# Second attention: the next image's values behind heads 11 and 15, its turned rows at slot 12 in two buffers

## The chip, the cores and the metric

The kernel runs on one core of a Trainium2 chip. Its engines are TensorE (PE in the profile, with its weight loads as PEld), VectorE (DVE), ScalarE (ACT), GpSimd (POOL) and SyncE (SP, which here only issues DMAs). Each runs its own list of instructions in order and they meet in semaphores. The metric is the device time of one execution in microseconds.

## What is computed

The program is two transformer layers on 8 images of 256 tokens with a class token ahead of them (257 rows, 256 wide). The part that the change touches is the attention of the second layer: sixteen heads, and beside them a sparse attention that keeps the 51 largest weights of every row.

```python
def _L1_attn_ref(src, ...):
    B, S, D, H, R, DFF = (4, 256, 256, 16, 64, 1024)   # S is 257 and B is 8 here
    q, k, v = jnp.split(src @ in_proj_w.T + in_proj_b, 3, axis=-1)     # then split into heads
    scores = jnp.einsum('bhqd,bhkd->bhqk', q, k) / math.sqrt(dh)
    ctx = jnp.einsum('bhqk,bhkd->bhqd', jax.nn.softmax(scores, axis=-1), v)
    dense_output = ctx @ out_proj_w.T + out_proj_b
    Q, K, V = src @ Qp_w.T + Qp_b, src @ Kp_w.T + Kp_b, src @ Vp_w.T + Vp_b
    aw = jax.nn.softmax(jnp.einsum('bqr,bkr->bqk', Q, K) / math.sqrt(R), axis=-1)
    topv, topi = jax.lax.top_k(aw, kk)                  # kk = 51
    sparse_attn = ...                                   # the kept weights, brought to sum 1
    fused = sig * dense_output + (1.0 - sig) * jnp.einsum('bqk,bkd->bqd', sparse_attn, V)
    x = _layernorm(src + fused, ln1_g, ln1_b)
```

## The kernel before

`fused_attention` works off the eight images in eight bodies, u = 0 to 7. Body 0 stands alone, bodies 1 to 4 are two turns of a hardware loop of two bodies each (`staged`), bodies 5 to 7 stand alone. A body finishes image u and prepares image u+1, and reads the rows of u+2; `p` is the half of a double buffer. The order on every engine is written out by hand, as a `body` for each.

On PE a body has 18 slots. Slots 0 to 13 hold the turned scores of image u (`turned_scores`, sixteen heads), each of which ScalarE turns into weights (`probs(u, j)`); four `quad`s (slots 4, 7, 10, 14) multiply four heads' weights with the values and wait for the four `probs`. Slot 0 projects the queries and keys of u+1 (`projected`), from the turned rows `xT`. Slots 10 to 17 hold the heads of u+1, two in a slot (`head_scores`), of which VectorE takes the maxima (`head_max`), and PE may be one head ahead of it. Between these stand the small steps: `class_query` (slot 8), the values of u+1 (`values`, two tiles, slots 8 and 9), its class weights, turned (`turn_class_probs`, 11), the turning of the kept sparse weights (`turn_weights`, 13, and `turn_class_weights`, 15), of the maxima (`turn_maxima`, 16 and 1), and of the rows of u+2 (`turn_rows`, 17). All of these go through one PSUM bank, `FB`, so each of them waits until ScalarE or VectorE has taken what the one before it left there. That order of the bank is what most of the changed waits say.

The scores of a head need the queries and keys as strips of a high and a low part. VectorE splits off the high part (`high_queries`, the tile `fa_qhl`), GpSimd makes the low part (`low_parts`), SyncE writes both to memory (`strips_out`) and reads them back in another layout (`strips_in`: two loads to `fa_qs`, four to `fa_ks`). Behind these in SyncE's list stands `class_values`: 16 KB, the class row of u+1, into `fa_vcb`. GpSimd makes `vblk` of it (`class_values` there). All of SyncE's DMAs go through one queue.

GpSimd's list for a body is: `base`, `low_parts`, `class_blocks`, `shared_context`, `share_weights(u, 0)`, `class_values(u+1)`, `share_weights(u, 1)`, `deviations(u+2)`, `routed_rows(u+3)` (four gathers), `low_maxima` twice. `deviations` makes scale and shift of the layer norm for the rows of u+2 and raises `norm_ready`; ScalarE's `rows(u+2)` waits for that, normalises the two tiles into `xn`, PE turns them, and ScalarE copies them into `xT` (`turned_rows`). VectorE's list has the fourteen rounds of the top 51 (`keep`, seven for each of two tiles), the mixing of image u+2's rows (`mix`), the class maximum, the additions for the values (`values`), sixteen head maxima and the reciprocal of the shares (`shares`).

Of the kernel before, what the change touches and what calls it, by code (L numbers as in the profile page):

```python
# [1548 lines left out]
def fused_attention(nc, mem, w, d, loads, sem, sb, pb):  # L1549
# [21 lines left out]
    xnc = sb("fa_xnc", [P, SEQ])  # L1571
    xTc = sb("fa_xTc", [P, KC, BATCH])
    xT = sb("fa_xT", [P, KC, TOK])
# [13 lines left out]
    vcb = sb("fa_vcb", [NH, 2, SEQ])  # L1587
# [8 lines left out]
    eT = sb("fa_eT", [P, 8, 2 * SEQ])  # L1596
    e0T = sb("fa_e0T", [P, 2, TOK])
# [73 lines left out]
    with nc.Block() as block:  # L1671
        @block.sync
        def _(sp):
# [3 lines left out]
            def class_values(u, p):  # L1677
                if not isinstance(u, int) or u:
                    sp.wait_ge(z["vblk_ready"], u)
                sp.dma_start(vcb[:, p, :], class_row(u)[:, 0:SEQ].broadcast_to([NH, SEQ])).then_inc(z["vc_in"], 16)  # L1680
# [85 lines left out]
            def body(u, p, more):  # L1766
# [5 lines left out]
                if more:  # L1772
# [6 lines left out]
                    values_out(u + 1, 1 - p)  # L1779
# [8 lines left out]
                shares_in(u)  # L1788

# [21 lines left out]
        def _(pool):  # L1811
# [86 lines left out]
            def class_values(u, p):  # L1898
# [3 lines left out]
                g.tensor_tensor(vblk[0:NH, p, :, 0:DH], vcb[:, p, :].rearrange("k (h d) -> k h d", h=NH),  # L1902
# [20 lines left out]
            def body(u, p, first, more, two, three):  # L1923
# [37 lines left out]
        def _(act):  # L1961
# [119 lines left out]
            def body(u, p, first, more, two, three):  # L2081
# [34 lines left out]
                probs(u, 14)  # L2116
                probs(u, 15)
                turned_weights(u)
                take_quad(u, p, 3)
                if two:  # L2120
                    rows(u + 2)
                if more:
                    sparse_probs(u + 1)
                turned_class_weights(u)
                if more:
                    turned_maxima(u + 1, 0)
                if two:
                    turned_rows(u + 2)
# [6 lines left out]
            turned_rows(0)  # L2135
# [12 lines left out]
            turned_rows(1)  # L2148
# [3 lines left out]
        def _(dve):  # L2152
# [277 lines left out]
        def _(pe):  # L2430
            mm = nc.tensor.matmul

            def turn_rows(u):
                pe.wait_ge(z["xn_ready"], u + 1)
                if not isinstance(u, int) or u:
                    pe.wait_ge(z["mt_taken"], 2 * u - 1)
# [6 lines left out]
            def projected(u, j, name):  # L2443
# [18 lines left out]
            def values(u, t):  # L2462
                if t == 0 and isinstance(u, int) and u == 0:
                    pe.wait_ge(z["x_taken"], 1)
                elif t == 0 and isinstance(u, int) and u == 1:
                    pe.wait_ge(z["e0_ready"], 2)
                elif t == 0:
                    pe.wait_ge(z["z_added"], u - 1)
# [3 lines left out]
                for k in range(KC):  # L2472
                    last = mm(ps[:, FB, :], xT[:, k, 1 + t * P:1 + (t + 1) * P], w["v"][:, k, :], start=(k == 0),
# [47 lines left out]
            def turn_maxima(u, k, more):  # L2521
# [950 lines left out]
```

## Time and profile before

| | us |
|---|---|
| median of the runs | 1258.26 |
| lowest and highest of the 3 runs | 1256.66, 1259.25 |
| the profiled execution | 1252.4 |
| span of its trace, first to last instruction | 1250.6 |
| second attention, turned head 0 of image 0 to the seventh body's split | 536.5 to 821.1 |

The trace counts from the first instruction. A row of a timeline gives the start, the time, the engine, the line of the kernel and what it writes and reads; in square brackets stand the idle time of the engine ahead of it and what ended that. Matmuls of float32 count twice. In the second attention PE works through its slots with few gaps up to the heads of the next image; the heads are paced by VectorE's maxima.

### The profile page before, as it was taken

The numbers are of one execution on the slowest core, as the hardware profiler recorded it, in microseconds if no ns is written. First come the engines' busy times: TensorE is split into PE (matmuls) and PEld (weight loads), VectorE is DVE, ScalarE is ACT, GpSimd is POOL, SyncE is SP. The second block draws the span as 40 slices with busy tenths as digits, with TensorE's granted clock in tenths as the row PEclk, the third lists the DMA queues.
The fourth block names the chain that finished last, engine by engine and source line by source line (L and its number), as shares of the span: only waits on it lengthen the run. The fifth ranks groups of instructions, "written<-read, shape, count | busy, mean of one in ns | idle before, by whom it ended". The sixth has DMA issues, their size and how long they took to land. (4 is left out here: it accounts for less than half of the span.)

```text
span 1250.6 us, 21868 instructions
## 1 busy us (share of the span) xinstructions
PE 1014.0 (81%) x6656; PEld 742.0 (59%) x6656; DVE 783.1 (63%) x1865; ACT 382.5 (31%) x943; POOL 466.2 (37%) x576
## 2 busy tenths in 40 slices
PE   0166889789999974478898888898879997788887
PEld 0155777486777752256565565565469996465555
DVE  7975666554222227276776777767607775688885
ACT  0242333112222221144334334343224451222221
POOL 4972010154000005214323324121137774476665
PEclk9978999859999996688988989998789998899999
DMA  9903500033121211652562652562050000000000
GB/s 316 344 5 124 214 0 1 23 121 115 61 62 59 60 39 48 105 111 65 111 120 58 115 117 70 94 121 95 23 162 0 0 0 1 1 9 17 8 17 18
DMA packets 66590, 94.85 MB, mean 76 GB/s; under 512 B 9176, under 2 KB 58792, under 8 KB 65232
## 3 DMA queue, kind: packets, MB, share of 16 engines
q1 hardware_dynamic: 63312, 85.48, 25.9%
q0 software_dynamic: 3200, 8.43, 2.1%
q8 instruction: 37, 0.61, 0.2%
q14 instruction: 41, 0.34, 0.1%
HBM read 53.28 MB, written 40.34 MB: 75 GB/s over the span
## 5 line engine op out<-in xcount | busy, mean ns | idle before, releaser
L1505 PE MATMUL ex_ps<-we_raw,ex_xT 128*128 x320 | 117.9, 492 | 0.0
L2259 DVE TENSOR_REDUCE fa_nm<-fa_ps 128x2 f32<-128x514 f32 x128 | 83.6, 690 | 42.4 <-PE fa_ps L2501 42.3
L2048 ACT ACTIVATE fa_eT<-fa_ps 128x512 f32<-128x512 f32 x128 | 73.4, 590 | 63.0 <-PE fa_ps L2554 61.5
L3293 PE MATMUL qf_ps<-qf_wg,qf_xT 128*128 128x352 f32 x272 | 89.4, 481 | 2.1 <-ACT qf_xT L3134 1.4
L2501 PE MATMUL fa_ps<-fa_ks,fa_qs 126*128 126x258 f32 x256 | 64.1, 355 | 32.6 <-DMA fa_ks<-fa_qk_rows 13.9
L451 PE MATMUL tk_ps<-tk_u,tk_qb 64*32 64x64 f32 x1024 | 26.5, 288 | 68.2 <-POOLq L318 56.7
L1419 DVE COPY ex_hT<-ex_ps 128x384 f32<-128x384 f32 x40 | 22.3, 558 | 92.6 <-PE ex_ps L1514 92.5
L2554 PE MATMUL fa_ps<-fa_qs,fa_ks 128*128 128x256 f32 x256 | 67.7, 358 | 7.2 <-ACT fa_eT L2048 7.0
L2501 PEld LDWEIGHTS fa_ps<-fa_ks,fa_qs 126*128 126x128 f32 x256 | 41.8, 211 | 52.4 <-issue 19.8
L3293 PEld LDWEIGHTS qf_ps<-qf_wg,qf_xT 128*128 128x128 f32 x272 | 50.7, 195 | 36.8 <-issue 6.8
L1505 PEld LDWEIGHTS ex_ps<-we_raw,ex_xT 128*128 128x128 f32 x320 | 55.6, 193 | 22.3 <-issue 1.5
L2924 PE MATMUL ff_ps<-ff_xT,wg_f 128*128 128x128 f32 x544 | 65.7, 281 | 3.2 <-ACT ff_xT L2823 3.2
L2924 PEld LDWEIGHTS ff_ps<-ff_xT,wg_f 128*128 128x128 f32 x544 | 65.5, 198 | 4.3 <-issue 3.5
L3281 PE MATMUL qf_ps<-qf_wd,qf_hT 128*128 128x256 f32 x204 | 51.6, 394 | 18.1 <-DVEq L3202 12.6
L451 PEld LDWEIGHTS tk_ps<-tk_u,tk_qb 64*32 64x32 f32 x1024 | 24.5, 154 | 70.0 <-issue 70.0
L2938 PE MATMUL ff_ps<-wg_f,ff_hid 128*128 128x256 f32 x272 | 63.0, 386 | 2.8 <-DVEq L2864 2.8
L1820 POOL DMA_INDIRECT fa_xn<-y_rows,pos_i x2 | 1.8, 878 | 166.3 <-POOLq L1105 166.0
L2554 PEld LDWEIGHTS fa_ps<-fa_qs,fa_ks 128*128 128x128 f32 x256 | 43.0, 203 | 31.7 <-issue 19.8
L1523 PE MATMUL ex_ps<-we_raw,ex_hT 128*128 x240 | 58.4, 379 | 0.7 <-DVE ex_hT L1419 0.7
L2938 PEld LDWEIGHTS ff_ps<-wg_f,ff_hid 128*128 128x128 f32 x272 | 51.4, 194 | 9.7 <-issue 3.2
L2830 ACT ACTIVATE ff_hid<-ff_ps,wg_c 128x128 f32<-128x128 f32 x136 | 36.9, 382 | 61.2 <-PE ff_ps L2924 61.1
L1523 PEld LDWEIGHTS ex_ps<-we_raw,ex_hT 128*128 128x128 f32 x240 | 45.5, 190 | 15.4 <-issue 1.0
(493 smaller groups left out, 2381.3 us busy)
## 6 DMA issues: line engine op xcount, KB each, us to landing
x_rows<-tk_zero SPq DMA_DIRECT2D x8, 2176.0 KB, 17.6
we_raw<-in_L_ffn_W SPq DMA_DIRECT2D x24, 384.0 KB, 8.3
fa_qs<-fa_qk_rows SPq DMA_DIRECT2D x16, 514.0 KB, 7.6
fa_ks<-fa_qk_rows SPq DMA_DIRECT2D x32, 257.0 KB, 10.2
ex_xin<-x_rows SPq DMA_DIRECT2D x40, 128.0 KB, 2.0
y_rows<-ex_y SPq DMA_DIRECT2D x40, 128.0 KB, 1.7
fa_rsb<-fa_rs_rows SPq DMA_DIRECT2D x32, 132.0 KB, 2.8
fa_qk_rows<-fa_qhl SPq DMA_DIRECT2D x32, 128.5 KB
```

What stands on the lines that cost most here:

```text
L451: last = nc.tensor.matmul(ps[outs, p, i * n:(i + 1) * n], QB[rows, p, r, j * HB // 2 + i, :], U[rows, p, r, j * HB // 2 + i, :], start=(r ...
L1505: last = mm(ps[:, bank + t % 2, 0:HD], xT[:, t % 2, k, :], raw[:, ds(e, 1), m, k * HD:(k + 1) * HD], start=(k == 0), stop=(k == KC - 1))
L1523: last = mm(ps[:, YB, 0:SEQ], hT[:, t % 2, j, :], raw[:, ds(e, 1), 2, j * SEQ:(j + 1) * SEQ], start=(j == 0), stop=(j == NJ - 1))
L2048: cp(eT[:, j % 8, :], ps[:, ST + j % 2, :], ACT.Exp).then_inc(z["e_ready"], 1)
L2259: nc.vector.tensor_reduce(nm[:, :, j], ps[:, b:b + 2, 0:TOK], AX.X, ALU.max, negate=True).then_inc(z["max_done"], 1)
L2501: last = mm(ps[:, b + t, 0:WID], qs[0:TOPS, p, head(j, 1 + t * P, P)], ks[0:TOPS, p, head(j, 0, WID)], start=True, stop=True)
L2554: last = mm(ps[:, ST + j % 2, c * SEQ:(c + 1) * SEQ], ks[:, p, head(j, 1 + c * P, P)], qs[:, p, head(j, 1, SEQ)], start=True, stop=True)
L2830: nc.scalar.activation(hid[:, p, f, :], ps[:, HB + 2 * p + f // 4, (f % 4) * P:(f % 4 + 1) * P], ACT.Relu, bias=w["c1"][:, f:f + 1]).then_ ...
L2924: last = mm(ps[:, HB + 2 * p + f // 4, (f % 4) * P:(f % 4 + 1) * P], w["f1"][:, k, f * P:(f + 1) * P], xT[:, p, k, :], start=(k == 0), sto ...
L2938: last = mm(ps[:, YB + p, 0:SEQ], hid[:, p, f, :], w["f2"][:, f, :], start=(f == 0), stop=(f == NF - 1))
L3281: last = mm(ps[:, YB, 0:SEQ], hT[0:n, c, :], wd[0:n, c, :], start=(c == 0), stop=(c == NH6 - 1))
L3293: last = mm(ps[:, GB + 2 * g + a, 0:HALF], xT[:, k, :], wg[:, g, k, a * HALF:(a + 1) * HALF], start=(k == 0), stop=(k == KC - 1))
```

## The change

It moves steps of a body and the waits that belong to them; no arithmetic is added or removed.

- PE: both tiles of the next image's values go from slots 8 and 9 to behind heads 11 and 15 (slots 15 and 17). `turn_rows(u+2)` goes from the end of slot 17 to slot 12, ahead of heads 4 and 5. `turn_class_weights` goes from slot 15 to 14, the first `turn_maxima` of u+1 from slot 16 to 15. The waits on the bank `FB` follow the new order. `xT` has two halves, so that the rows of u+2 may be copied while those of u+1 are still in use.
- ScalarE: `rows(u+2)` goes from the end of the body to between `probs(u, 10)` and `probs(u, 11)`, `turned_rows(u+2)` to behind `probs(u, 14)`, the copies of the values from slots 10 and 11 to the end; `turned_class_weights` goes ahead of `sparse_probs`.
- VectorE: the additions for the values go from slots 8 and 9 to behind the maxima of heads 13 and 15.
- GpSimd: `deviations(u+2)` goes ahead of `share_weights(u, 1)`, and the first `low_maxima` ahead of the gathers.
- SyncE: `values_out` goes to the end of the body. `vcb` has one buffer in place of two, and `xnc` lies inside `eT`.

```diff
-    xT = sb("fa_xT", [P, KC, TOK])
+    xT = sb("fa_xT", [P, 2, KC, TOK])
-    vcb = sb("fa_vcb", [NH, 2, SEQ])
+    vcb = sb("fa_vcb", [NH, SEQ])
+    xnc = eT[:, 7, 0:SEQ]
 # SyncE, body
-                    values_out(u + 1, 1 - p)
...
                 shares_out(u)
                 shares_in(u)
+                if more:
+                    values_out(u + 1, 1 - p)
 # GpSimd, body
                     class_values(u + 1, 1 - p)
-                share_weights(u, 1)
                 if two:
                     deviations(u + 2)
+                share_weights(u, 1)
+                if more:
+                    low_maxima(u + 1, 0)
                 if three:
                     routed_rows(u + 3)
                 if more:
-                    low_maxima(u + 1, 0)
                     low_maxima(u + 1, 1)
 # ScalarE, body
                 probs(u, 10)
-                if more:
-                    values(u + 1, 1 - p, 0)
-                else:
+                if two:
+                    rows(u + 2)
+                if not more:
                     class_row_probs()
                 probs(u, 11)
-                if more:
-                    values(u + 1, 1 - p, 1)
...
                 probs(u, 14)
+                if two:
+                    turned_rows(u + 2, p)
                 probs(u, 15)
                 turned_weights(u)
                 take_quad(u, p, 3)
-                if two:
-                    rows(u + 2)
+                turned_class_weights(u)
                 if more:
                     sparse_probs(u + 1)
-                turned_class_weights(u)
-                if more:
                     turned_maxima(u + 1, 0)
-                if two:
-                    turned_rows(u + 2)
+                    values(u + 1, 1 - p, 0)
+                    values(u + 1, 1 - p, 1)
 # VectorE, body
-                    if sl in (8, 9) and more:
-                        values(u + 1, 1 - p, sl - 8)
...
+                            if j in (13, 15):
+                                values(u + 1, 1 - p, (j - 13) // 2)
 # PE, waits on the bank FB
             def turn_rows(u):
                 pe.wait_ge(z["xn_ready"], u + 1)
-                if not isinstance(u, int) or u:
-                    pe.wait_ge(z["mt_taken"], 2 * u - 1)
+                if isinstance(u, int) and u == 1:
+                    pe.wait_ge(z["mt_taken"], 1)
+                elif not isinstance(u, int) or u:
+                    pe.wait_ge(z["pt_taken"], u)
...
             def turn_weights(u, more, two):
                 pe.wait_ge(z["wk_ready"], 2 * u + 2)
-                if more:
+                if two:
+                    pe.wait_ge(z["x_taken"], u + 3)
+                elif more:
                     pe.wait_ge(z["pt_taken"], u + 2)
 # PE, body
-                    if sl in (8, 9) and more:
-                        values(u + 1, sl - 8)
                     if sl == 11 and more:
                         turn_class_probs(u + 1)
+                    if sl == 12 and two:
+                        turn_rows(u + 2)
                     if sl == 13:
-                        turn_weights(u, more)
-                    if sl == 15:
+                        turn_weights(u, more, two)
+                    if sl == 14:
                         turn_class_weights(u)
-                    if sl == 16 and more:
-                        turn_maxima(u + 1, 0, True)
+                    if sl == 15 and more:
+                        turn_maxima(u + 1, 0)
...
-                    if sl == 17 and two:
-                        turn_rows(u + 2)
+                    if sl in (15, 17) and more:
+                        values(u + 1, 1 - p, (sl - 15) // 2)
```

On ScalarE, from the third group of weights to the third quad's copy, body 0 (`fa_eT` are the weights of a head, `fa_cx` a quad's copy, `fa_pc`, `fa_s2row` and `fa_e0T` the class weights, `fa_v` the values, `fa_xn` the normalised rows). Before:

```order
L2048 ACTIVATE fa_eT<-fa_ps 128x512 x4
L2055 ACTIVATE fa_cx<-fa_ps 128x257
L2020 ACTIVATE fa_pc<-fa_ps,fa_nmc 16x257
L2023 ACTIVATE fa_s2row<-fa_ps 1x257
L2027 ACTIVATE fa_e0T<-fa_pc 16x1
L2048 ACTIVATE fa_eT<-fa_ps 128x512
L2012 ACTIVATE fa_v<-fa_ps 128x16x16
L2048 ACTIVATE fa_eT<-fa_ps 128x512
L2012 ACTIVATE fa_v<-fa_ps 128x16x16
L2048 ACTIVATE fa_eT<-fa_ps 128x512
L2055 ACTIVATE fa_cx<-fa_ps 128x257
```

And after the change, in the same place:

```order
L2050 ACTIVATE fa_eT<-fa_ps 128x512 x4
L2057 ACTIVATE fa_cx<-fa_ps 128x257
L2022 ACTIVATE fa_pc<-fa_ps,fa_nmc 16x257
L2025 ACTIVATE fa_s2row<-fa_ps 1x257
L2029 ACTIVATE fa_e0T<-fa_pc 16x1
L2050 ACTIVATE fa_eT<-fa_ps 128x512
L1975 ACTIVATE fa_xn<-h,fa_dev 128x256 x2
L2050 ACTIVATE fa_eT<-fa_ps 128x512 x2
L2057 ACTIVATE fa_cx<-fa_ps 128x257
```

The two copies of values are gone from there, and the normalisation of the rows of u+2 stands between the weights of heads 10 and 11.

On GpSimd, the middle of body 0 (`fa_wk` is `share_weights`, `fa_vblk` is `class_values`, `fa_dev` are the four steps of `deviations`, `fa_at` and `fa_got` the gathers, `fa_nms` is `low_maxima`). Before:

```order
L1915 TENSOR_SCALAR fa_wk<-fa_wk,fa_r 128x257
L1902 TENSOR_TENSOR fa_vblk<-fa_vcb,ident 16x16x16
L1915 TENSOR_SCALAR fa_wk<-fa_wk,fa_r 128x257
L1839 TENSOR_SCALAR fa_dev<-fa_av 128x2
L1841 TENSOR_TENSOR fa_dev<-fa_dev,mhalf 128x2
L1843 TENSOR_TENSOR fa_dev<-fa_av,fa_dev 128x2
L1846 TENSOR_SCALAR fa_dev<-fa_dev 128x2
L1826 COPY fa_at<-pos_i 128x4
L1820 DMA fa_got<-y_rows,fa_at 128x256 x4
L1920 TENSOR_TENSOR fa_nms<-fa_nm,fa_nms 128x2x8 x2
```

After:

```order
L1916 TENSOR_SCALAR fa_wk<-fa_wk,fa_r 128x257
L1903 TENSOR_TENSOR fa_vblk<-fa_vcb,ident 16x16x16
L1840 TENSOR_SCALAR fa_dev<-fa_av 128x2
L1842 TENSOR_TENSOR fa_dev<-fa_dev,mhalf 128x2
L1844 TENSOR_TENSOR fa_dev<-fa_av,fa_dev 128x2
L1847 TENSOR_SCALAR fa_dev<-fa_dev 128x2
L1916 TENSOR_SCALAR fa_wk<-fa_wk,fa_r 128x257
L1921 TENSOR_TENSOR fa_nms<-fa_nm,fa_nms 128x2x8
L1827 COPY fa_at<-pos_i 128x4
L1821 DMA fa_got<-y_rows,fa_at 128x256 x4
```

The deviations moved from behind the second `share_weights` to ahead of it, and stay behind `class_values`.

On PE, the heads from 8 on, body 0 (two heads are a row x4 of `fa_ks,fa_qs`; `fa_k,fa_q` are the sparse scores, `fa_wk` 1x128 is `turn_class_weights`, `fa_nms` is `turn_maxima`, `fa_xn` is `turn_rows`). Before:

```order
L2501 MATMUL fa_ps<-fa_ks,fa_qs 128x258 x4
L2508 MATMUL fa_ps<-fa_k,fa_q 128x257 x2
L2593 MATMUL fa_ps<-ident,fa_wk 1x128 x2
L2501 MATMUL fa_ps<-fa_ks,fa_qs 128x258 x4
L2533 MATMUL fa_ps<-ident,fa_nms 16x128 x2
L2501 MATMUL fa_ps<-fa_ks,fa_qs 128x258 x8
L2439 MATMUL fa_ps<-ident,fa_xn 128x128 x4
```

After:

```order
L2601 MATMUL fa_ps<-ident,fa_wk 1x128 x2
L2500 MATMUL fa_ps<-fa_ks,fa_qs 128x258 x4
L2507 MATMUL fa_ps<-fa_k,fa_q 128x257 x2
L2538 MATMUL fa_ps<-ident,fa_nms 16x128 x2
L2500 MATMUL fa_ps<-fa_ks,fa_qs 128x258 x4
L2472 MATMUL fa_ps<-wf_v,fa_xT 128x512 x2
L2500 MATMUL fa_ps<-fa_ks,fa_qs 128x258 x8
L2472 MATMUL fa_ps<-wf_v,fa_xT 128x512 x2
```

The values came in behind heads 11 and 15, and the turning of the rows has left the end of the body.

## Rows read from the trace of the kernel before

**Rows 1.** The page: its first line, and the group of head maxima on VectorE.

```profile
span 1250.6 us, 21868 instructions
...
L2259 DVE TENSOR_REDUCE fa_nm<-fa_ps 128x2 f32<-128x514 f32 x128 | 83.6, 690 | 42.4 <-PE fa_ps L2501 42.3
```

**Rows 2.** Timeline of VectorE (start, us, engine, line, operation): splits, one reciprocal.

```profile
541.11 0.43 DVE L1006 TENSOR_SCALAR fa_qhl<-fa_qf 128x514 int32<-128x514 int32 x1 [1.01 <-ACT fa_qf L1989]
...
683.75 0.42 DVE L1006 TENSOR_SCALAR fa_qhl<-fa_qf 128x514 int32<-128x514 int32 x1
...
730.85 0.43 DVE L1006 TENSOR_SCALAR fa_qhl<-fa_qf 128x514 int32<-128x514 int32 x1 [1.47 <-ACT fa_qf L1989]
...
772.48 0.36 DVE L2317 RECIPROCAL fa_rs<-fa_sm 128x33 f32<-128x33 f32 x1
...
775.96 0.42 DVE L1006 TENSOR_SCALAR fa_qhl<-fa_qf 128x514 int32<-128x514 int32 x1
...
821.11 0.43 DVE L1006 TENSOR_SCALAR fa_qhl<-fa_qf 128x514 int32<-128x514 int32 x1 [1.29 <-ACT fa_qf L1989]
```

**Rows 3.** Timeline of PE, body 3 from slot 8, and head 15 of body 4.

```profile
702.57 1.98 PE L2473 MATMUL fa_ps<-wf_v,fa_xT 128*128 128x512 f32 x4
703.99 0.80 PE L2554 MATMUL fa_ps<-fa_qs,fa_ks 128*128 128x256 f32 x2
...
708.79 0.60 PE L2566 MATMUL fa_ps<-fa_e0T,fa_vblk 128*128 128x257 f32 x2
...
710.45 0.74 PE L2501 MATMUL fa_ps<-fa_ks,fa_qs 126*128 126x258 f32 x4
...
723.84 0.80 PE L2501 MATMUL fa_ps<-fa_ks,fa_qs 126*128 126x258 f32 x2 [0.19 <-DVE fa_nm L2259]
...
771.03 0.51 PE L2501 MATMUL fa_ps<-fa_ks,fa_qs 126*128 126x258 f32 x2 [0.20 <-DVE fa_nm L2259]
```

**Rows 4.** Timeline of GpSimd, body 3: `class_values`, first and last step of the deviations.

```profile
708.84 0.61 POOL L1902 TENSOR_TENSOR fa_vblk<-fa_vcb,ident 16x256 f32<-16x256 f32 x1 [13.27 <-DMA fa_vcb<-fa_vc_rows]
...
710.64 0.23 POOL L1839 TENSOR_SCALAR fa_dev<-fa_av 128x2 f32<-128x2 f32 x1
...
712.16 0.24 POOL L1846 TENSOR_SCALAR fa_dev<-fa_dev 128x2 f32<-128x2 f32 x1 [0.20 <-POOL fa_dev L1843]
```

**Rows 5.** SyncE's issue, DMA issues (KB, us to landing), and the tile `fa_vcb`.

```profile
696.13 0.42 SPq L1680 DMA_DIRECT2D fa_vcb<-fa_vc_rows  x1
...
fa_ks<-fa_qk_rows SPq DMA_DIRECT2D x1, 257.0 KB, 12.8
fa_vcb<-fa_vc_rows SPq DMA_DIRECT2D x1, 16.0 KB, 12.6
...
  DMA fa_vcb<-fa_vc_rows: 94.9, 7
...
DMA to landing us min/median/max: 1.5/12.3/13.1
```

**Rows 6.** Timeline of ScalarE, body 3: weights of head 11, values, normalised rows.

```profile
706.07 0.57 ACT L2048 ACTIVATE fa_eT<-fa_ps 128x512 f32<-128x512 f32 x1
...
708.75 0.38 ACT L2012 ACTIVATE fa_v<-fa_ps 128x256 f32<-128x256 f32 x1 [2.12 <-PE fa_ps L2473]
...
717.34 1.08 ACT L1973 ACTIVATE fa_xn<-h,fa_dev 128x256 f32 x2
```

**Rows 7.** Timeline, body 4: `class_values` on GpSimd, quad 2 on PE.

```profile
755.66 0.61 POOL L1902 TENSOR_TENSOR fa_vblk<-fa_vcb,ident 16x256 f32<-16x256 f32 x1 [13.57 <-DMA fa_vcb<-fa_vc_rows]
...
755.99 0.60 PE L2566 MATMUL fa_ps<-fa_e0T,fa_vblk 128*128 128x257 f32 x2
```

**Rows 8.** PE, body 0: timeline, and half-microsecond windows (busy, PEclk, DMA share, GB/s).

```profile
559.50:560.00 0.50, 0.00 (x0) 0.86 0.97 132
...
562.06 3.75 PE L2473 MATMUL fa_ps<-wf_v,fa_xT 128*128 128x512 f32 x4 [4.82 <-DVE fa_v L2244]
...
566.50:567.00 0.50, 0.50 (x14) 0.81 0.00 0
```

More of the change, by code:

```diff
@@ L1679, in class_values @@
                     sp.wait_ge(z["vblk_ready"], u)
-                sp.dma_start(vcb[:, p, :], class_row(u)[:, 0:SEQ].broadcast_to([NH, SEQ])).then_inc(z["vc_in"], 16)
+                sp.dma_start(vcb[:, :], class_row(u)[:, 0:SEQ].broadcast_to([NH, SEQ])).then_inc(z["vc_in"], 16)
             def sparse_class_values(u, p):
@@ L1901, in class_values @@
                     pool.wait_ge(z["quad_ps"], QUADS * (u - 1))
-                g.tensor_tensor(vblk[0:NH, p, :, 0:DH], vcb[:, p, :].rearrange("k (h d) -> k h d", h=NH),
+                g.tensor_tensor(vblk[0:NH, p, :, 0:DH], vcb[:, :].rearrange("k (h d) -> k h d", h=NH),
                                 bc(ident[0:NH, 0:NH], 2, DH), ALU.mult).then_inc(z["vblk_ready"], 1)
@@ L2457, in sparse_operands, with values @@
                     for k in range(KC):
-                        last = mm(ps[0:R, SB + j, 0:TOK], w["qk2"][:, k, j * R:(j + 1) * R], xT[:, k, :],
+                        last = mm(ps[0:R, SB + j, 0:TOK], w["qk2"][:, k, j * R:(j + 1) * R], xT[:, p, k, :],
                                   start=(k == 0), stop=(k == KC - 1))
                     last.then_inc(z["q2_ps"], 1)
-            def values(u, t):
+            def values(u, p, t):
                 if t == 0 and isinstance(u, int) and u == 0:
                     pe.wait_ge(z["x_taken"], 1)
-                elif t == 0 and isinstance(u, int) and u == 1:
-                    pe.wait_ge(z["e0_ready"], 2)
                 elif t == 0:
-                    pe.wait_ge(z["z_added"], u - 1)
+                    pe.wait_ge(z["mt_taken"], 2 * u + 1)
                 else:
@@ L2472, in values @@
                 for k in range(KC):
-                    last = mm(ps[:, FB, :], xT[:, k, 1 + t * P:1 + (t + 1) * P], w["v"][:, k, :], start=(k == 0),
+                    last = mm(ps[:, FB, :], xT[:, p, k, 1 + t * P:1 + (t + 1) * P], w["v"][:, k, :], start=(k == 0),
                               stop=(k == KC - 1))
@@ L2512, in turn_class_probs @@
                 pe.wait_ge(z["pc_ready"], u + 1)
-                pe.wait_ge(z["va_taken"], 2 * u + 2)
-                pe.wait_ge(z["v2_taken"], 2 * u + 2)
+                if isinstance(u, int) and u == 0:
+                    pe.wait_ge(z["va_taken"], 2)
+                    pe.wait_ge(z["v2_taken"], 2)
+                elif isinstance(u, int) and u == 1:
+                    pe.wait_ge(z["e0_ready"], 2)
+                else:
+                    pe.wait_ge(z["z_added"], u - 1)
                 pe.sem_inc(z["pe_go"], 1)
@@ L2527, in turn_maxima @@
                         pe.wait_ge(z["wc_taken"], u)
-                elif more:
-                    pe.wait_ge(z["x_taken"], u + 2)
-                else:
-                    pe.wait_ge(z["mt_taken"], 2 * u + 1)
+                elif isinstance(u, int) and u == 0:
+                    pe.wait_ge(z["x_taken"], 2)
+                else:
+                    pe.wait_ge(z["va_taken"], 2 * u + 2)
+                    pe.wait_ge(z["v2_taken"], 2 * u + 2)
                 for t in range(2):
@@ L2673, in _ @@
             turn_rows(0)
[L2674 to L2676 removed]
+            projected(0, 0, 0, "q_ps")
+            projected(0, 0, 1, "k_ps")
+            sparse_operands(0, 0)
             for k in range(KC):
@@ L2684, in _ @@
             last.then_inc(z["sbo_ps"], 1)
-            values(0, 0)
-            values(0, 1)
+            values(0, 0, 0)
+            values(0, 0, 1)
             class_query(0)
```

37 lines of the change are left out of this document (17 added, 20 removed).

## The prediction

> **What bounds the kernel now.** From the page I took the span and VectorE's line of head maxima [rows 1]: busy shares over the whole program decide nothing here, and the stage that the diff touches has to be read alone. It is the second attention, eight bodies (u = 0 to 7), each working off image u and preparing u+1. I then read VectorE's timeline for one event that comes once in a body, the split of the next image's queries [rows 2]: from the first (541.11) to the seventh (821.11) are 280.0 us for six bodies, 46.7 us each. Next I read body 3 engine by engine. On PE [rows 3], slots 8 and 9 hold the two value tiles (the first from 702.57), then come quad 2 at 708.79, head 0 of the next image at 710.45 and head 15 at 723.84. In slots 8 to 10 PE is held by the values that the change takes away, so one would expect the heads to move forward.
>
> The last views are the DMA queue and GpSimd, and they say otherwise. GpSimd stands idle for 13.27 us in front of `class_values`, until 708.84, for the DMA of `fa_vcb` [rows 4]. SyncE issued that 16 KB copy at 696.13 and it took 12.6 us, so it lands at about 708.73; the last k strip, issued just ahead, took 12.8 us [rows 5]. The wait is there in every body from 0 to 6: 94.9 us in 7 times, with 12.3 us to landing in the middle, and 1.5 us in the one case where nothing was queued ahead [rows 5]. Now nobody minds: behind it on GpSimd stand `share_weights`, `deviations` and the gathers, and ScalarE uses the deviations only at 717.34 [rows 6], 5 us after they are ready.
>
> **The change part by part.**
>
> *Rows moved to slot 10 on ScalarE.* `rows(u+2)` now stands between `probs(10)` and `probs(11)`. It waits for `norm_ready`, that is for this body's `deviations`. These were moved ahead of one `share_weights`, but still stand behind `class_values`, hence behind the strips. Queued behind the wait on ScalarE is `probs(11)`; for that waits quad 2 on PE, and behind quad 2 stand heads 0 and 1 and with them VectorE's maxima. The new chain from the landing of `fa_vcb` is: 0.11 to the start of `class_values`, 0.61 for it, 0.1 to the first step of the deviations, 1.76 for the four steps (710.64 to 712.40) [rows 4], 0.1 for the signal, 1.08 for the two normalisations, 0.5 for `probs(11)`, which overlaps a little with what is ahead of it [rows 6], and 0.1 for the signal to PE: 4.36 us. So quad 2 starts at 708.73 + 4.36 = 713.1 instead of 708.79: **+4.3** in body 3. In body 4 the same subtraction is 755.55 + 4.36 - 755.99 = 3.9 [rows 7]. I take +4.2. It holds in bodies 0 to 5, the ones with an image u+2. The landing itself does not move against the split, 708.73 - 683.75 = 25.0 us in body 3 and 755.55 - 730.85 = 24.7 in body 4 [rows 2, 4, 7], since the strips that fill this time are unchanged.
>
> A page speaks for the change here. The rows show 12.6 us for 16 KB behind the strips, and 1.5 us alone [rows 5]. The Trainium skill, "DMA: Bandwidth & Descriptors", section "Anatomy of one DMA — SWDGE (gpsimd) path", gives a DMA a fixed part of about 2.0 us plus its bytes over 436 GB/s; by that the copy would land some 2 us after its issue, and the sum would lose its first term (rival b). The section "Queues, rings and completion order" of the same page of the Trainium skill says that each DMA engine takes the descriptors of a ring in order, and the trace sides with that one.
>
> *PE's idle time and its clock.* Slots 8 to 10 lose two tiles of values, and PE, but for two pairs of scores, has nothing from about 703 to 713. The trace has such a hole: in body 0 PE idles 4.82 us until 562.06; the granted clock falls from its upper level to 0.50 (1.2 of 2.4 GHz) at 559.8 and is back at 566.6, 4.6 us after the restart [rows 8]. Half speed for 4.6 us loses 2.3 us of PE's work; nothing if VectorE's pace hides it, 3.4 if the low level lasts half as long again (an estimate from the same row). It falls on quad 2 (1.66 at full clock, 708.79 to 710.45 [rows 3]) and the first heads, ahead of which VectorE has nothing left to do, so I take **+2.2**, near the row.
>
> *Values behind head 11.* PE issues a tile in 1.42 us (702.57 to 703.99 [rows 3]). Put between heads 11 and 12, it delays head 12 by 1.42. VectorE has one maximum left by then, 0.69 [rows 1], and its pace of at most that a head is slower than PE's, so it makes up 0.2 at most: **+1.2** until head 15. The take on VectorE fits behind maximum 13. `turn_rows` in slot 12 costs PE some 0.3 us where it is level with VectorE; I count that in the range.
>
> *Values behind head 15 and the way to the next split.* Before, head 15 to split took 730.85 - 723.84 = 7.0 us after body 3, at half clock, and 775.96 - 771.03 = 4.9 after body 4, at full clock [rows 2, 3]. The wait for the turned rows goes out of it. In comes VectorE's wait for the second tile: 0.35 until PE can start, 1.98 for the tile [rows 3], 0.38 for ScalarE's copy [rows 6], 0.4 for the addition; then the reciprocal of the shares and the rounds, which take 775.96 - 772.48 = 3.5 us to the split [rows 2]: 6.6 in all, 8.0 at half clock. The difference lies between -0.4 and +3.1; most old bodies are of the 7.0 kind, hence **+0.7**.
>
> *At no cost.* The single buffer of `vcb`: its DMA waits on the same signal as before. `values_out`: 256 KB move to the end of SyncE's list, ahead of the next strips, which could wait up to 0.8 us for them (in the range), or not at all while the split is later than the shares' broadcast. The class rows inside `fa_eT` and the two buffers of `xT` add no instruction.
>
> Sum for a body: 4.2 + 2.2 + 1.2 + 0.7 = 8.3 us; six bodies: 50 us. Body 6 has no rows to wait for: its heads can come 1.7 us sooner, which the values take back: 0. The profiled execution took 1252.4 us (span 1250.6 [rows 1], 1.8 around it) and would take 1302; the median of the runs lies 5.9 above it (1258.26), so I predict **1308 us**.
>
> **The rivals.**
> (a) Only the wait counts: VectorE's pace hides the low clock. 4.2 + 1.2 + 0.7 = 6.1, six times: 37, **1295**. For it: from head 2 on VectorE is the slower of the two. Against: quad 2 and the first heads have no cover.
> (b) Not slower: the `fa_vcb` copy lands early, the deviations are done before `probs(10)` and ScalarE never stands. Then the heads wait for the last k strip, which lands at about 708.8 [rows 5], 1.6 us sooner than 710.45, against +1.2 and +0.7: +0.3 a body, **1260**, no change. It decides from the point where the copy lands by 702.8, 6.7 us after its issue: 4.36 later quad 2 starts, and 1.66 after that the strip is there. Against it stands every landing of the trace but the first.
> (c) Everything late: the low clock lasts (3.4), half clock at the end of the body too (2.5), 0.8 for `values_out` and 0.3 for the turned rows: 4.2 + 3.4 + 1.2 + 2.5 + 1.1 = 12.4, six times: 74, **1332**.
> (d) As (b), and the values hide in the wait that PE has ahead of head 11 and in the time for the turned rows, without any of the new costs: 1.6 less a body, six times: **1249**.
>
> **How the numbers follow.** Forecast 0.55, (a) 0.23, (c) 0.12, (b) 0.06, (d) 0.04. The range for 8 in 10 begins below (a), where the wait stands almost alone (4.2 + 0.2, six times 26: 1284), and ends just short of (c): **1284 to 1328**. A measurement of this kernel tells about 0.2% (2.5 us) from no change: slower 0.90, same 0.06, faster 0.04.
>
> **What would show it.** ScalarE's normalisations stand 5 to 6 us for GpSimd's deviations in six bodies; GpSimd still waits some 13 us for `fa_vcb`; quad 2 starts 4.4 us behind that landing; the granted clock is low there; 54 to 56 us lie between two splits; VectorE idles some 6 us ahead of head 0. Wrong would be: deviations that are ready before `probs(10)`; a landing of `fa_vcb` far from 25 us behind the split; splits about 47 us apart.

## The result and the profile after

The changed kernel takes 1314.51 us (median of 10 runs, 1311.17 to 1319.07); the kernel before took 1261.64 on the same chip (10 runs, 1256.24 to 1262.97). The ratio is 1.043, with a 95% interval of 1.0409 to 1.045: slower by 53 us. The profiled execution took 1312.93 us, 1311.2 of it the span.

The page of the kernel after, the two lines that answer to [rows 1]:

```profile
span 1311.2 us, 21864 instructions
...
L2258 DVE TENSOR_REDUCE fa_nm<-fa_ps 128x2 f32<-128x514 f32 x128 | 83.7, 689 | 112.9 <-PE fa_ps L2500 112.5
```

The 128 head maxima cost what they cost before (83.7 us), but VectorE now stands 112.9 us in front of them instead of 42.4. So the work has not grown; somebody delivers later. VectorE's timeline gives the place, by the same event as in [rows 2], the split of the next image's queries (start, us, engine, line, operation; seven rows, of which four stand here):

```profile
544.16 0.43 DVE L1006 TENSOR_SCALAR fa_qhl<-fa_qf 128x514 int32<-128x514 int32 x1 [1.95 <-ACT fa_qf L1991]
...
653.62 0.42 DVE L1006 TENSOR_SCALAR fa_qhl<-fa_qf 128x514 int32<-128x514 int32 x1
...
711.00 0.42 DVE L1006 TENSOR_SCALAR fa_qhl<-fa_qf 128x514 int32<-128x514 int32 x1
...
873.57 0.43 DVE L1006 TENSOR_SCALAR fa_qhl<-fa_qf 128x514 int32<-128x514 int32 x1
```

From the first to the seventh it is 329.4 us, 54.9 for a body where it was 46.7: 49.4 us in six bodies. The other 11.2 us of the span's 60.6 lie ahead of the first split (3.1) and behind the seventh (8.1); the section on the prediction comes back to them.

Who waits for whom, in the waits of the stretch from 536 to 874 us (us in total, times, longest):

```profile
DVE fa_nm L2258 <- PE fa_ps L2500: 84.4, 37, 11.6
POOL fa_vblk L1903 <- DMA fa_vcb<-fa_vc_rows: 79.8, 6, 13.6
...
PE fa_ps L2572 <- ACT fa_eT L2050: 40.4, 6, 8.0
...
ACT fa_xn L1975 <- POOL fa_dev L1847: 34.5, 6, 7.2
```

Read from the second line on, this is the chain of the prediction: GpSimd waits 13.3 us a body for the copy of `fa_vcb`, ScalarE's normalised rows wait 5.75 for GpSimd's deviations, quad 2 on PE waits 6.7 for ScalarE's weights, and VectorE waits for PE's heads. Body 2 shows it engine by engine (timelines of GpSimd, ScalarE, PE and VectorE; they answer to [rows 3, 4, 6]):

```profile
678.51 0.61 POOL L1903 TENSOR_TENSOR fa_vblk<-fa_vcb,ident 16x256 f32<-16x256 f32 x1 [13.64 <-DMA fa_vcb<-fa_vc_rows]
...
680.73 0.24 POOL L1847 TENSOR_SCALAR fa_dev<-fa_dev 128x2 f32<-128x2 f32 x1 [0.20 <-POOL fa_dev L1844]
...
674.97 0.57 ACT L2050 ACTIVATE fa_eT<-fa_ps 128x512 f32<-128x512 f32 x1
681.10 1.09 ACT L1975 ACTIVATE fa_xn<-h,fa_dev 128x256 f32 x2 [5.57 <-POOL fa_dev L1847]
682.10 1.06 ACT L2050 ACTIVATE fa_eT<-fa_ps 128x512 f32<-128x512 f32 x2
...
675.59 0.50 PE L2559 MATMUL fa_ps<-fa_qs,fa_ks 128*128 128x256 f32 x2 [3.60 <-ACT fa_eT L2050]
682.80 1.22 PE L2572 MATMUL fa_ps<-fa_e0T,fa_vblk 128*128 128x257 f32 x2 [6.71 <-ACT fa_eT L2050]
...
684.19 1.91 PE L2580 MATMUL fa_ps<-fa_eT,fa_v 128*32 128x256 f32 x16
686.03 1.14 PE L2500 MATMUL fa_ps<-fa_ks,fa_qs 126*128 126x258 f32 x4
...
686.87 2.59 DVE L2258 TENSOR_REDUCE fa_nm<-fa_ps 128x2 f32<-128x514 f32 x4 [9.93 <-PE fa_ps L2500]
```

The copy lands at 678.4; quad 2 starts at 682.80, 4.4 us later. Its matmuls take 1.22 where they took 0.60, and head 0 follows 3.23 us behind it instead of 1.66. The windows of this place say why (us from to, busy us of PE, PEld, DVE, ACT, POOL, PEclk, DMA share, GB/s):

```profile
668.00:672.00 4.00, 3.99 (x45) 1.63 (x43) 3.35 (x11) 0.98 (x3) 0.00 (x0) 1.00 1.02 130
672.00:676.00 4.00, 0.41 (x2) 0.30 (x2) 3.39 (x12) 1.30 (x4) 0.00 (x0) 1.00 0.70 103
676.00:682.00 6.00, 0.09 (x1) 0.00 (x0) 0.83 (x4) 0.90 (x2) 2.82 (x6) 0.56 0.04 9
682.00:686.00 4.00, 3.20 (x34) 1.31 (x34) 0.00 (x0) 1.16 (x3) 0.12 (x1) 0.50 0.01 4
686.00:690.00 4.00, 3.90 (x28) 3.37 (x24) 2.90 (x5) 2.07 (x6) 0.00 (x0) 0.89 0.00 0
```

PE works 0.5 us in the ten from 672 to 682, the granted clock falls to 0.50 (1.2 of 2.4 GHz), and it is back some 4 us after the restart: a mean of 0.89 from 686 to 690. Over the bodies 0 to 5 it is back between 4.1 and 5.0 us behind quad 2, but for body 4, where that takes 9.1 us.

### The profile page after: what moved, and what is told of

Same layout as the page of the kernel before. It is cut to its first block and busy times, and to the rows that moved or that the text cites. A ratio compares the mean times of both kernels' runs of the same rounds, so it can differ in the third digit from the quotient of the medians.

```text
span 1311.2 us, 21864 instructions
## 1 busy us (share of the span) xinstructions
PE 1013.8 (77%) x6656; PEld 740.3 (56%) x6656; DVE 781.8 (60%) x1865; ACT 383.0 (29%) x943; POOL 466.7 (36%) x576
## 5 line engine op out<-in xcount | busy, mean ns | idle before, releaser
L2258 DVE TENSOR_REDUCE fa_nm<-fa_ps 128x2 f32<-128x514 f32 x128 | 83.7, 689 | 112.9 <-PE fa_ps L2500 112.5
L2559 PE MATMUL fa_ps<-fa_qs,fa_ks 128*128 128x256 f32 x256 | 64.6, 345 | 29.9 <-ACT fa_eT L2050 29.9
L1419 DVE COPY ex_hT<-ex_ps 128x384 f32<-128x384 f32 x40 | 22.3, 558 | 92.5 <-PE ex_ps L1514 92.4
L451 PE MATMUL tk_ps<-tk_u,tk_qb 64*32 64x64 f32 x1024 | 22.2, 256 | 71.0 <-POOLq L318 57.2
L2500 PEld LDWEIGHTS fa_ps<-fa_ks,fa_qs 126*128 126x128 f32 x256 | 43.8, 221 | 53.9 <-issue 26.3
L451 PEld LDWEIGHTS tk_ps<-tk_u,tk_qb 64*32 64x32 f32 x1024 | 20.6, 134 | 72.5 <-issue 72.3
L2572 PE MATMUL fa_ps<-fa_e0T,fa_vblk 128*128 128x257 f32 x64 | 24.2, 464 | 42.4 <-ACT fa_eT L2050 42.4
## 6 DMA issues: line engine op xcount, KB each, us to landing
x_rows<-tk_zero SPq DMA_DIRECT2D x8, 2176.0 KB, 17.5
```

The source lines that it names most:

```text
L451: last = nc.tensor.matmul(ps[outs, p, i * n:(i + 1) * n], QB[rows, p, r, j * HB // 2 + i, :], U[rows, p, r, j * HB // 2 + i, :], start=(r ...
L2258: nc.vector.tensor_reduce(nm[:, :, j], ps[:, b:b + 2, 0:TOK], AX.X, ALU.max, negate=True).then_inc(z["max_done"], 1)
L2500: last = mm(ps[:, b + t, 0:WID], qs[0:TOPS, p, head(j, 1 + t * P, P)], ks[0:TOPS, p, head(j, 0, WID)], start=True, stop=True)
L2559: last = mm(ps[:, ST + j % 2, c * SEQ:(c + 1) * SEQ], ks[:, p, head(j, 1 + c * P, P)], qs[:, p, head(j, 1, SEQ)], start=True, stop=True)
```

## The bodies cut into pieces

To size the terms, each body is cut at six rows that every kernel here has: the split, quad 2 and head 0 on PE, the first and the last head maximum and the reciprocal of the shares on VectorE. The table gives the mean over bodies 0 to 5 of each profile, in us; the kernels of the experiments are named by the part that they change. A profile is one execution, and it can lie some us off the median of its kernel (before: 1252.4 against 1261.64; before + early rows: 1294.4 against 1288.92), so the table gives the places and the runs give the totals.

| kernel | split to quad 2 | to head 0 | to first maximum | to end of last | to end of reciprocal | to next split | body |
|---|---|---|---|---|---|---|---|
| before | 24.95 | 1.71 | 0.57 | 14.27 | 0.57 | 4.60 | 46.67 |
| after | 29.03 | 3.23 | 0.87 | 16.14 | 2.05 | 3.57 | 54.90 |
| before + early rows | 29.33 | 3.01 | 0.87 | 14.67 | 0.57 | 3.73 | 52.19 |
| after, deviations first | 23.17 | 3.19 | 0.84 | 16.42 | 2.06 | 3.59 | 49.26 |
| after, copy first | 23.31 | 3.23 | 0.85 | 16.87 | 2.05 | 3.61 | 49.93 |
| after + 5 matmuls | 29.30 | 1.74 | 0.58 | 15.93 | 2.05 | 3.57 | 53.17 |
| deviations first + 4 matmuls | 23.29 | 2.00 | 0.62 | 16.13 | 2.05 | 3.60 | 47.70 |
| deviations first, values as before | 25.15 | 1.77 | 0.58 | 14.83 | 0.57 | 3.74 | 46.65 |
| the same, turned rows behind head 9 | 25.25 | 1.95 | 0.58 | 14.38 | 0.58 | 3.75 | 46.48 |

## The experiments

**The wait alone, put into the kernel before.** ScalarE's rows move ahead, and GpSimd's deviations with them; values and turned rows stay.

```diff
 # before, ScalarE
                 if more:
                     values(u + 1, 1 - p, 0)
+                if two:
+                    rows(u + 2)
                 probs(u, 11)
...
-                if two:
-                    rows(u + 2)
 # before, GpSimd
+                if two:
+                    deviations(u + 2)
                 share_weights(u, 1)
-                if two:
-                    deviations(u + 2)
```

> The kernel before, with one part of the change alone: ScalarE's rows of image u+2 between its copies of the two value tiles in slot 10 (they were behind quad 3), and GpSimd's deviations ahead of its second share weights. The values stay in slots 8 and 9, the turned rows in slot 17. Theory: the wait alone: quad 2 at about 29.1 us behind the split instead of 25.0, six bodies by 4.1 = 25 more, 1286; with half clock behind the idle time 2.2 more each, 1299. Rival: the values among the heads are what costs, and the wait is hidden: 1262.

Measured: 1288.92 us against 1258.76 of before on the same chip, ratio 1.0235 (1.0211 to 1.026), 30 us more, between the 1286 of the wait alone and the 1299 with the clock. Quad 2 comes 29.3 us behind the split, as in the kernel after. Timelines of ScalarE and PE in its body 3:

```profile
733.88 1.09 ACT L1973 ACTIVATE fa_xn<-h,fa_dev 128x256 f32 x2 [5.50 <-POOL fa_dev L1846]
...
735.58 1.22 PE L2566 MATMUL fa_ps<-fa_e0T,fa_vblk 128*128 128x257 f32 x2 [4.40 <-ACT fa_eT L2048]
...
738.81 1.23 PE L2501 MATMUL fa_ps<-fa_ks,fa_qs 126*128 126x258 f32 x4
```

Moving these two calls gives the 5.5 us of ScalarE and the half clock at quad 2, even with a value tile on PE just ahead of the idle time (4.40 us here). In the table it is 5.5 us a body: 4.4 of wait and 1.6 of clock, 0.4 more in the heads, and 0.9 back ahead of the split.

**The wait taken out of the kernel after.** Two edits, each by itself: the deviations ahead of the class values on GpSimd, or the copy of the class values issued first in the body on SyncE.

```diff
 # after, GpSimd
                 share_weights(u, 0)
+                if two:
+                    deviations(u + 2)
                 if more:
                     class_values(u + 1, 1 - p)
-                if two:
-                    deviations(u + 2)
```

```diff
 # after, SyncE
                 if more:
+                    class_values(u + 1, 1 - p)
                     strips_out(u + 1, 1 - p, 0, 0, "qh_ready", "q_out", "q_in")
...
                     strips_in(u + 1, 1 - p, 1, "k_out", "k_in")
-                    class_values(u + 1, 1 - p)
```

> The kernel after, with GpSimd's deviations of image u+2 ahead of its class values instead of behind them. Theory: ScalarE's rows in slot 10 wait only because the deviations stand behind the wait for the class values' copy, so the 5.6 us wait of ScalarE goes in bodies 0 to 5, and quad 2 starts at about 21 us behind the split instead of 29. By the prediction's sum 4.2 us of wait and 2.2 us of half clock go from six bodies: 1314.5 - 38 = 1276. Rival, read from body 6 of the kernel after, which has no rows to wait for and is 2.9 us longer than before nonetheless: head 0 then waits for the last k strip at 26 us, and the values among the heads cost 2.9 us, not 1.9: 1261.6 + 7 x 2.9 + 6 of the two ends = 1288.

> The kernel after, with the copy of the class values issued by SyncE at the start of the body, ahead of the strips, instead of behind the last k strip. Theory: the wait comes from the place of this copy in the DMA queue; issued first it lands before GpSimd asks for it, the deviations are ready before ScalarE's rows, and the time is that of the kernel with the deviations moved (1276 to 1288), within 3 us. Rival: the order on GpSimd alone is the cause and an early copy is still late (it lands some 12 us behind its issue wherever it stands): 1314.

Measured: 1281.08 us with the deviations first (ratio 1.0163, 1.0131 to 1.0194) and 1282.07 with the copy first (1.0189, 1.0165 to 1.0213). Both give the same, 32 to 33 us below the kernel after (30 to 34 by the ratios, which allow for the other chip), between the two expectations. DMA issues (KB, median us from issue to landing) of the kernel with the copy first, in the stretch from 536 to 874 us:

```profile
fa_vcb<-fa_vc_rows SPq DMA_DIRECT2D x7, 16.0 KB, 2.7
```

The same 16 KB take 2.7 us there and took 12.3 behind the strips [rows 5]: the place in the queue makes the price. The Trainium skill, page "DMA: Bandwidth & Descriptors", section "Queues, rings and completion order", has each DMA engine take the descriptors of a ring in order, and these two medians agree with it. The fixed part of about 2.0 us in the same page's section "Anatomy of one DMA — SWDGE (gpsimd) path" of the Trainium skill is given for DMAs of GpSimd's path, while SyncE issues this copy; the measured value lies 0.7 us above it.

But the kernel is still 22 us slower than before. Timelines of ScalarE and PE with the deviations first, body 4:

```profile
766.23 1.08 ACT L1975 ACTIVATE fa_xn<-h,fa_dev 128x256 f32 x2
...
766.37 0.50 PE L2559 MATMUL fa_ps<-fa_qs,fa_ks 128*128 128x256 f32 x2 [3.59 <-ACT fa_eT L2050]
767.91 1.22 PE L2572 MATMUL fa_ps<-fa_e0T,fa_vblk 128*128 128x257 f32 x2 [1.04 <-ACT fa_eT L2050]
...
771.14 1.23 PE L2500 MATMUL fa_ps<-fa_ks,fa_qs 126*128 126x258 f32 x4
```

The rows no longer wait, and quad 2 comes at 23.2 us behind the split, 1.8 sooner than before, though not at the 21 that was expected. Head 0 comes at 26.4, only 0.3 sooner: PE, without the two value tiles, stands 3.59 and 1.04 us ahead of quad 2, and runs it at half clock. The windows of this body (columns as above) show how long:

```profile
762.00:766.00 4.00, 0.78 (x4) 0.30 (x2) 3.35 (x13) 0.98 (x4) 0.00 (x0) 1.00 0.82 106
...
768.00:774.00 6.00, 6.00 (x46) 3.82 (x47) 1.41 (x3) 1.33 (x4) 1.54 (x2) 0.50 0.00 0
774.00:777.00 3.00, 3.00 (x16) 3.00 (x15) 2.15 (x4) 1.41 (x4) 0.00 (x0) 0.50 0.00 0
```

Here PE works through the first heads at 0.50, and first to last maximum takes 17.5 us; so it is in body 2 (17.3), while the other four bodies, with the clock back 3.5 to 4.9 us behind quad 2, take some 15.9. With the copy first four of the six bodies are of the long kind. The rest of the 22 us is what the values cost behind heads 11 and 15; the experiments that follow part the two.

**The clock by itself.** Matmuls whose results nobody uses are put into PE's idle time ahead of quad 2, with 16 and then with 5 of them; and 4 in slot 8 of the kernel with the deviations first.

```diff
 # after, PE
+            def filler(u, p):
+                pe.wait_ge(z["k_taken"], KC * (u + 1))
+                for i in range(16):
+                    mm(ps[:, SB + 2 + i % 2, :], xT[:, p, i % KC, 1:1 + P], w["v"][:, i % KC, :], start=True, stop=True)
...
+                    if sl == 10 and two:
+                        filler(u + 1, 1 - p)
                     if sl in (4, 7, 10, 14):
                         quad(u, p, {4: 0, 7: 1, 10: 2, 14: 3}[sl])
```

> The kernel after, with 16 matmuls of 512 columns added on PE ahead of quad 2 in bodies 0 to 5; their results are not used. They fill some 5.7 of the 6.7 us in which PE waits for ScalarE. Theory: the low clock at quad 2 comes from this idle time; the granted clock stays at its upper level, quad 2 to head 0 takes 1.7 us instead of 3.2 and the first heads follow faster: 2.2 us less in six bodies, 1301. Rival: the heads' pace is VectorE's and the clock costs nothing there: 1314. A third: the clock falls later for the added work, and the time stays or grows.

> The kernel after with the same added matmuls ahead of quad 2, 5 instead of 16: 16 took 13.9 to 16.2 us, so 5 take 4.3 to 6.6 and end before ScalarE releases quad 2. Theory: the granted clock is up at quad 2, head 0 comes 1.66 us behind quad 2 instead of 3.23 and the first maximum 0.65 behind head 0 instead of 0.9; from there to the last maximum 15.95 us as in the run with 16, so 1.9 us less in each of six bodies: 1303. Rival: the time taken from the first heads comes back ahead of the last k strip or in VectorE's pace: 1314.

> The kernel after with the deviations ahead of the class values, and in slot 8 of bodies 0 to 5 four added matmuls of 512 columns on PE whose results are not used, where the first value tile stood before: some 3.4 us in the 3.6 us of idle time ahead of turned scores 11. Theory: without the wait it is PE's idle time and half clock that keep head 0 at 26.4 us; filled, quad 2 at 23.2 to 23.5 and head 0 1.65 behind it at 24.9 to 25.2, 1.8 less in six bodies, 1270. Rival, the prediction's reason in its rival of an early copy: head 0 waits for the last k strip at 25 to 26, and 1.3 or less is gained: 1273 to 1281.

The 16 were too many: 1351.47 us, ratio 1.0734 (1.071 to 1.0758). The third theory had the time grow, but for a clock that falls later; it was up at quad 2 in all six bodies. The matmuls took 13.9 to 16.2 us instead of 5.7, since each stands in the trace as two matmuls of 0.43 us, and so they outlasted the gap by some 8 us. What the run still shows is the pieces behind them: quad 2 to head 0 in 1.65, at full clock, and every body's heads in 15.95.

With 5 it is 1303.54 us, ratio 1.0361 (1.0336 to 1.0385), where 1303 was expected. PE's timeline and windows, body 3, and two windows of body 4:

```profile
726.97 4.45 PE L2479 MATMUL fa_ps<-wf_v,fa_xT 128*128 128x512 f32 x10
733.92 0.69 PE L2577 MATMUL fa_ps<-fa_e0T,fa_vblk 128*128 128x257 f32 x2 [2.51 <-ACT fa_eT L2050]
...
735.68 0.75 PE L2505 MATMUL fa_ps<-fa_ks,fa_qs 126*128 126x258 f32 x4
```

```profile
726.90:731.50 4.60, 4.52 (x12) 1.77 (x11) 0.96 (x4) 0.00 (x0) 1.62 (x4) 1.00 0.03 3
731.50:733.90 2.40, 0.00 (x0) 0.00 (x0) 0.00 (x0) 1.68 (x4) 1.31 (x3) 1.00 0.00 0
733.90:735.70 1.80, 1.78 (x35) 0.87 (x35) 0.00 (x0) 0.38 (x1) 0.00 (x0) 1.00 0.00 0
...
780.00:784.00 4.00, 4.00 (x7) 1.48 (x6) 0.75 (x4) 0.00 (x0) 0.85 (x3) 0.60 0.03 3
...
787.20:789.20 2.00, 1.93 (x35) 1.02 (x36) 0.00 (x0) 0.47 (x2) 0.00 (x0) 1.00 0.00 0
```

More work, and the kernel is 11 us faster than the change without it (9 by the ratios, which allow for the other chip): quad 2 starts no sooner, but it runs at 1.00, and head 0 follows in 1.76 us. Only in body 3 had the clock stayed at 1.00 all the time. In the other five bodies it fell to 0.50 as in the kernel after, and was back before the added matmuls ended, as the windows of body 4 show; there they took 5.9 to 7.2 us (4.3 to 6.6 were expected) and left 0 to 1.6 us ahead of quad 2. So the added work does not always keep the clock up; it lets the low stretch pass over work that nobody waits for. That is the clock's term, 1.7 us a body in the whole and 2.0 in the pieces behind quad 2, and it is not hidden behind VectorE. With 4 in slot 8 of the kernel with the deviations first it is 1269.66 us, ratio 1.0085 (1.0059 to 1.011), where 1270 was expected. Head 0 then comes at 25.3 us behind the split, so the last k strip had landed by then, and what kept head 0 at 26.4 was the clock. It is so in bodies 1 to 5, where the clock stays at 1.00 and head 0 follows quad 2 in 1.75 us; in body 0 it falls in spite of the four matmuls, and head 0 takes 3.24 us as without them.

**The values back in slots 8 and 9.** The kernel with the deviations first, with the value tiles where they stood before; early rows, turned rows in slot 12 and the two buffers stay.

```diff
 # after with the deviations first, PE (ScalarE and VectorE likewise, with the waits of before)
-                    if sl in (15, 17) and more:
-                        values(u + 1, 1 - p, (sl - 15) // 2)
+                    if sl in (8, 9) and more:
+                        values(u + 1, 1 - p, sl - 8)
```

> The kernel after, with the deviations ahead of the class values and with the value tiles back in slots 8 and 9 on PE, ScalarE and VectorE; the rows in slot 10, the turned rows in slot 12 and their two buffers stay. Theory: of the 22 us that the kernel with the deviations moved still loses to before, all lie in the values: 1.75 a body between head 0 and the last maximum, 1.5 from there to the reciprocal of the shares. Back in slots 8 and 9 they cost nothing, head 0 comes at 26.7 us behind the split as before, and the turned rows in slot 12 save up to 0.9 a body ahead of the split: 1253 to 1259. Rival: the 22 us come from another part (the values' copy out at the end of SyncE's list, the turned rows in slot 12): 1275 to 1281.

Measured: 1257.76 us against 1258.24, ratio 1.0 (0.9988 to 1.0012). All 22 us hang on the place of the values, by the time that they take among the heads and by the idle time, and with it the low clock, that they leave ahead of quad 2; the copy at the end of SyncE's list and the single buffer, which stay in this kernel, cost nothing that shows in its time. The table gives also what the turned rows are worth: 0.86 us less between reciprocal and split, and 0.56 more from the first to the last maximum, because the transposes of slot 12 stand among heads where PE sets the pace. They cancel but for 0.3, and that goes ahead of quad 2.

**The turned rows behind head 9.** The same kernel, with the transposes where PE waits for VectorE anyway.

```diff
 # PE (ScalarE: turned_rows behind turned_class_weights)
-                    if sl == 12 and two:
-                        turn_rows(u + 2)
...
                             head_scores(u + 1, 1 - p, j)
+                            if j == 9 and two:
+                                turn_rows(u + 2)
                             if j == 9:
                                 sparse_scores(u + 1)
```

> The run with the value tiles back in slots 8 and 9, and in it the turned rows behind head 9 instead of in slot 12 (PE's transposes ahead of the sparse scores, ScalarE's copy behind the turned class weights). That run took, as a mean of six bodies, 14.83 us from the first to the last maximum where before took 14.27, and 3.74 from the shares' reciprocal to the split where before took 4.60. Theory: the 0.56 are the transposes in slot 12, where PE sets the pace; behind head 9 PE waits 0.55 for VectorE anyway, so they hide there, the gain ahead of the split stays, and 0.5 a body goes: 1254 to 1256. Rival: the sparse scores or the maxima wait for them in the new place, or the end of the body loses its 0.86 again: 1258.

Measured: 1256.51 us against 1258.96, ratio 0.9972 (0.9954 to 0.999): 2.5 us below the kernel before, just above the expected 1254 to 1256, and so a little better than both kernels. PE's timeline, body 4:

```profile
769.54 0.72 PE L2504 MATMUL fa_ps<-fa_ks,fa_qs 126*128 126x258 f32 x4
770.34 0.63 PE L2442 MATMUL fa_ps<-ident,fa_xn 128*128 128x128 f32 x4
770.82 1.14 PE L2511 MATMUL fa_ps<-fa_k,fa_q 128*128 128x257 f32 x4
```

The transposes fill the gap between head 9 and the sparse scores, and the heads are back at 14.4 us. Its profiled bodies differ from each other by more than the gain (43.9 to 50.8 us), so the runs carry this verdict, not the one profile.

## Why the prediction was right, point by point

The forecast was 8.3 us a body and 1308 us; measured are 8.2 us a body and 1314.5. By its terms:

- **Rows in slot 10, the wait: +4.2. Measured +4.08** (24.95 to 29.03). The landing of `fa_vcb` stayed where it was (GpSimd starts `class_values` 24.05 to 25.23 us behind the split, before 24.15 to 25.61), and quad 2 follows 4.40 us behind the landing, where the prediction's chain gave 4.36. Putting the wait into the kernel before costs 30 us, the clock behind it included; taking it out of the kernel after gives 32 to 33.
- **PE's clock: +2.2. Measured +2.0** (1.52 from quad 2 to head 0, 0.30 to the first maximum, 0.2 in the heads of body 4, where the clock is low for 9.1 us and the heads take 17.18 instead of 15.9); the added matmuls give that back. The row taken from body 0, 4.6 us until the clock is back, fits five of the six bodies (4.1 to 5.0). Rival (a), in which VectorE hides the clock, falls with the run of 5 matmuls.
- **Values behind head 11: +1.2. Measured +1.1** (15.93 in the run of 5 matmuls, 14.83 with the values as before). From the first to the last maximum it is 1.87 more in the kernel after; the rest is the 0.2 of the clock and 0.56 for the transposes of the turned rows, which the kernel with the values as before has too. These the prediction had seen as 0.3 and left to the range.
- **The end of the body: +0.7. Measured +0.45.** The second tile costs 1.48 up to the reciprocal; the turned rows, ready early, give 1.03 back ahead of the split.

With the 0.56 of the transposes these make 8.2. The mechanism was right, term by term; that the sum agrees to 0.1 us is partly luck, for the 0.56 that the sum left out is made up by four terms that were put 0.1 to 0.25 too high. Nor is it proof of the terms that 30.2 us for early rows in the kernel before and 22.3 for the rest with the wait taken out make 52.5 together, against 52.9 for the change: the low clock is in both runs, and in the second quad 2 comes 1.8 us sooner than before, so the two do not part the terms.

The whole, 1308, is 6.5 us short. Of these 3.4 are the base: the forecast added 50 us to 1258.26, and the kernel before took 1261.64 in the later runs. The change itself is 52.9 instead of 50.

Three things the prediction had wrong:

- **Body 6 at 0.** The step was that its heads come 1.7 us sooner and the values take that back. Quad 2 comes 3.5 us sooner than before, at half clock, but PE then stands 1.53 us ahead of head 0, with no releaser named. The last k strip, issued at 887.19, took 12.4 us and landed at 899.6, 0.1 us ahead of head 0. Head 0 comes 26.2 us behind the split, only 0.4 sooner than before. The strips are late because SyncE begins to write them 1.9 us behind the split (0.5 before): the shares' broadcast and the values' copy stand ahead of them in its list, and the split comes only 2.2 us behind the reciprocal (3.7 before). The prediction had up to 0.8 us for this in its range; here it is 1.4. From the first maximum to the reciprocal it is 3.8 us more, 3.4 net. Body 7 starts from there and brings the first matmul of the feed-forward stage at 104.2 us behind the seventh split instead of 98.1. That is 6 us more, and it stays in the run without the wait (106.9), but not in the kernel before with the early rows alone (99.9), nor with the values as before (98.0): the values again. The way through body 7 is not taken apart. How much of the 6 us is in the 52.9 is open, as the two profiled executions lie 60.6 us apart. PE's timeline, SyncE's, and the landing of the strip that was issued at 887.19:

```profile
895.00 1.12 PE L2572 MATMUL fa_ps<-fa_e0T,fa_vblk 128*128 128x257 f32 x2
...
899.73 0.72 PE L2500 MATMUL fa_ps<-fa_ks,fa_qs 126*128 126x258 f32 x4 [1.53 <-issue]
...
977.80 1.18 PE L2922 MATMUL ff_ps<-ident,ff_x 128*128 128x128 f32 x4 [3.99 <-ACT ff_x L507]
...
874.90 0.42 SPq L1728 DMA_DIRECT2D fa_v_rows<-fa_v  x1
875.43 2.46 SPq L1697 DMA_DIRECT2D fa_qk_rows<-fa_qhl  x4
...
887.19 0.42 SPq L1712 DMA_DIRECT2D fa_ks<-fa_qk_rows  x1
...
DMA to landing us min/median/max: 12.4/12.4/12.4
```

- **Rival (b), 1260 us.** Its condition was tried: with the copy first the deviations are ready some 17 us behind the split, long before the rows. The time was 1282, not 1260. The step that failed is the 1.6 us by which the heads come sooner: without the value tiles PE idles ahead of quad 2 even when nobody is late, and the clock takes the gain back. Head 0 comes 26.5 us behind the split, 0.1 sooner than before, and the low clock lengthens the heads too (2.6 us more than before, 0.56 of it the transposes, where the rival had 1.2). The prediction had counted the low clock in its sum, but left it out of this rival.
- **VectorE's idle time, some 6 us.** It is 9.93 in body 2. VectorE no longer takes the values in slots 8 and 9 and is done with what stands ahead of the maxima at 23.3 us behind the split (before, in body 3, at 26.3); that moves the start of its idle time, not its end.

The 3.1 us ahead of the first split are not the change's. The kernel before with the early rows is the same program up to there as before and has its first split at 546.4; in the profiles of these kernels it lies between 541.1 and 546.4.

## What to carry to other kernels

Before a step is moved ahead on one engine, follow what it waits for to the end of that chain, here three engines back to a 16 KB copy behind strips in a DMA queue: a wait that nobody minds becomes the path as soon as something is placed behind it. Work that seems to block an engine may be filling a gap and holding its clock up; what its removal gives is to be counted with the clock at which the rest then runs. And a step among others costs by the place: the same transposes cost 0.56 us a body where PE sets the pace, and 0.1 where PE waits.

## What the runs showed of the hardware

Matmuls without any use made a kernel faster: 5 in each of six bodies, 4.5 to 7.2 us of added work in each, took 9 to 11 us from the whole, because quad 2 and the first heads ran at a granted clock of 1.00, where they ran at 0.50 in the kernel without them. In one body the clock had stayed up, with 2.5 us of idle time left ahead of quad 2; in five it had fallen and was back before the added matmuls ended. Four matmuls in the kernel with the deviations first kept it at 1.00 in five bodies, with 0.5 to 1.2 us of idle time left ahead of quad 2, and not in body 0, with 2.06 and 0.66 us. And a matmul of 512 columns in f32 stands in the trace as two of 0.43 us, which the first size of that experiment did not count.
